# VectorE's program in an alternating order: searches, gate products and selection steps

## The chip, the cores and the metric

One core of a Trainium2 chip runs the whole program. The metric is the device time of one execution in microseconds (us). Three runs of the kernel before gave a median of 1894.53 us (1893.95 to 1898.67).

## The reference

Eight sequences of 1024 tokens, 128 channels, pass through three layers with residuals: half a feed-forward layer, an attention-like mixing layer, and half the same feed-forward layer again. The feed-forward layer picks experts by product keys and adds a small gated MLP:

```python
q = (hidden_states @ w_queries.T).reshape(b, t, 2, h, n)
sim = jnp.einsum('btphn,hkpn->pbthk', q, keys)          # 2 halves, 4 heads, 128 keys
sx, ix = jax.lax.top_k(sim[0], k)                       # k = 8
sy, iy = jax.lax.top_k(sim[1], k)
all_scores = (sx[..., :, None] + sy[..., None, :]).reshape(b, t, h, k * k)
scores, pos = jax.lax.top_k(all_scores, k)
indices = jnp.take_along_axis(all_idx, pos, axis=-1)    # of 2048 experts
ew = silu(einsum(hidden, down_embed[indices])) * softmax(scores)
experts_states = einsum(ew, up_embed[indices])
mlp = silu(hidden @ w_gate.T) * (hidden @ w_up.T) @ w_down.T
return mlp + experts_states
```

The mixing layer (cumulative sums of exp-weighted values between two matrix products) stands between the two feed-forward passes; the change does not touch it.

## The kernel before, in words

**Tiles and stages.** The 8192 tokens are 64 tiles of 128, in 16 blocks of four tiles. Each feed-forward pass walks the 16 blocks; nothing is gathered. All 2048 experts are evaluated for each token on TensorE (PE), and the chosen ones are weighted through a gate that PE builds from two one-hot matrices. Three blocks are in work at once: while block n is weighted and summed, block n+1 is searched and selected, and block n+2 is normalised and its first tile searched. Blocks 0 and 1 and the last two are written out, the rest is a hardware loop over pairs of blocks.

**VectorE (DVE)** runs one hand-written program per block (`body`), on these steps:
- `statistics`: mean and variance of block n+2 (`bn_stats` L897, `bn_aggr` L900, `veps` L902). GpSimd (POOL) then computes `rstd` (L821) and normalises in two steps (L827, L830).
- `search`: for one tile, MAX8 of eight key rows (four x rows, four y rows; L915), then their positions (L918; a MATCH_VALUE_LOAD and a FIND_INDEX8 each, the x rows on 24 candidates, the y rows on 128). ScalarE (ACT) has copied the keys out of PSUM into `sim`, which has two halves, and into `cand_x`.
- `select`: the pair sums `pair` (L925, L928), `step_x` (L931), MAX8 of 16 rows of pairs (`score`, L934), their positions (`pos`, L937), and a chain of small steps from there to `picked` (L942 to L966). `wexp` (L943) goes to ACT for its Exp.
- `spread`: the softmax weight and the two coordinates of each slot (`wsum` L973, its reciprocal L975, `ab` L978 and L985, `bclamp` L979, the weight L982), transposes (L987 to L989), copies in pairs (L992 to L998), the first one-hot `hot_a` (L1001) and its weighted forms `vw` (L1009, four instructions).
- `one_hot`: `hot_b` of one tile (L1024). `weigh`: `sg` times the gate of one tile, in two halves (L1035), the gate read from PSUM. `residual` (L1040).

DVE is in order. A `wait_ge` in front of an instruction holds it until a semaphore is up, and every instruction raises one when its result is written. A step that reads the result of the instruction just before it therefore waits for that write. In front of searches `wait_apart` puts the wait on a one-element memset (L214).

**The order per block, before:** one_hot(n,1); residual(n-1); statistics(n+2); weigh(n,0); search(n+1,1); one_hot(n,2); weigh(n,1); search(n+1,2); one_hot(n,3); search(n+1,3); weigh(n,2); select(n+1); weigh(n,3); search(n+2,0); spread(n+1); one_hot(n+1,0).

**The others.** PE, per block: sims of (n+1,2), experts down (n,1), gates(n,0), sims (n+1,3), gates(n,1), up (n,0), down (n,2), up (n,1), gates(n,2), down (n,3), the turn of block n+2, up (n,2), gates(n,3), sims (n+2,0), down (n+1,0), the MLP of n+1, sims (n+2,1), up (n,3). `gates` (L613) needs the one-hot of its tile; gates(n,0) and gates(n,1) need `vbd`, which SyncE's queue copies from `vw` by DMA in two parts, and each half of `gates` needs the product `sg` of the tile before, which frees its PSUM. `up` (L627) needs both halves of `sg`. ACT takes the results out of PSUM in the same order. POOL, per block: `rstd`, the two normalising steps, the low parts of the turned block (L834), and at the end the MLP's product of `act_g` and `act_u` (L870), once ACT has copied the last `act_u` (L758).

Of the kernel before, what the change touches and what calls it, by code (L numbers as in the profile page):

```python
# [26 lines left out]
P = 128  # L27
TPB = 4
# [15 lines left out]
def emit(nc, x, w_qkv_t, w_swiglu_t, w_out_t, w_queries, keys_t, down_t, up, w_gu_t, w_down_t, out):  # L44
# [5 lines left out]
    with ExitStack() as ctx:  # L50
# [197 lines left out]
        def bank(kind, j=0):  # L248
# [6 lines left out]
        steps = (["pairs_a", "pairs_b", "step_x"] + ["score"] * (TPB * H) + ["pos"] * (TPB * H)  # L255
                 + ["pos_2", "shifted", "bits", "pick_x", "rank_2", "prod_x", "pick_y", "prod_y", "half", "quarter",
                    "picked", "wsum", "winv", "a", "bclamp", "weight",
                    "b", "w_t", "a_t", "b_t", "w_hi", "a_2", "b_2", "w_lo", "hot_a"])
# [623 lines left out]
        def _(dve):  # L882
# [5 lines left out]
            def statistics(n, base):  # L888
# [9 lines left out]
                wait_apart(dve, stat_d, 9 * n + TPB)  # L898
                for t in range(TPB):
                    dve.bn_aggr(mv[:, t, :], stats[:, t, :]).then_inc(stat_d, 1)  # L900
                dve.wait_ge(stat_d, 9 * n + 8)
                dve.tensor_scalar(veps[:], mv[:, :, 1], LN_EPS, None, ALU.add).then_inc(stat_d, 1)  # L902

            def search(n, t):

                wait_apart(dve, sim_out, 8 * n + 2 * t + 2)
                views = []
                for m in range(t * H, (t + 1) * H):
                    views += [(cand_x[:, m, NA:], sim[:, t % 2, (m % H) * NK:(m % H + 1) * NK],
                               idx_x[:, m, 1:1 + K], cand_x[:, m, :])]  # L910
                for m in range(t * H, (t + 1) * H):
                    keys = sim[:, t % 2, (H + m % H) * NK:(H + m % H + 1) * NK]
                    views += [(top_y[:, m, :], keys, idx_y[:, m, :], keys)]
                for best, keys, _, _ in views:
                    dve.max(best, keys).then_inc(top_d, 1)  # L915
                wait_apart(dve, top_d, 64 * n + 16 * t + 2 * H)
                for best, _, where, among in views:
                    dve.max_index(where, best, among).then_inc(top_d, 1)  # L918

            def select(n):  # L920

                slots = TPB * H * K
                dve.wait_ge(top_d, 64 * n + 64)
# [7 lines left out]
                dve.tensor_tensor(step_x[:], idx_x[:, :, 1:1 + K], idx_x[:, :, 0:K], ALU.subtract).then_inc(tail_d, 1)  # L931
                wait_apart(dve, tail_d, at(n, "pairs_b"))
# [6 lines left out]
                by_rank = [P, slots, K // 2, 2]  # L939
                pick_x, pick_y = [by_pair(pick[:, s].rearrange("p m k i -> p (m k) i")) for s in range(2)]  # L940
                dve.wait_ge(tail_d, at(n, "pos"))
                dve.tensor_copy(pos_2[:], pos[:].rearrange("p m k -> p (m k)")[:, :, None].broadcast_to([P, slots, 2])).then_inc(tail_d, 1)  # L942
                dve.tensor_tensor(wexp[:], score[:], score[:, :, 0:1].broadcast_to([P, TPB * H, K]),  # L943
                                  ALU.subtract).then_inc(tail_d, 1)
# [24 lines left out]
            def spread(n, odd):  # L969

                flat = "p m k -> p (m k)"
                dve.wait_ge(exp_d, n + 1)
                dve.tensor_reduce(wsum[:], wexp[:], AX.X, ALU.add).then_inc(tail_d, 1)  # L973
                dve.wait_ge(tail_d, at(n, "wsum"))
                dve.reciprocal(wsum[:], wsum[:]).then_inc(tail_d, 1)  # L975

# [8 lines left out]
                dve.tensor_tensor(ab[:, 1, :], bclamp[:], picked[:, 1].rearrange(flat), ALU.max).then_inc(tail_d, 1)  # L985
                dve.wait_ge(tail_d, at(n, "b"))
                dve.transpose(w_t[:], wexp[:].rearrange(flat)).then_inc(tail_d, 1)  # L987
                dve.transpose(ab_t[:, 0, :], ab[:, 0, :]).then_inc(tail_d, 1)
                dve.transpose(ab_t[:, 1, :], ab[:, 1, :]).then_inc(tail_d, 1)  # L989
                twice = [P, TPB * GR, 2]  # L990
                dve.wait_ge(tail_d, at(n, "w_t"))
                dve.tensor_copy(w_2[:, 0], w_t[:, :, None].broadcast_to(twice)).then_inc(tail_d, 1)  # L992
                dve.wait_ge(tail_d, at(n, "a_t"))
                dve.tensor_copy(a_2[:], ab_t[:, 0, :, None].broadcast_to(twice)).then_inc(tail_d, 1)
                dve.wait_ge(tail_d, at(n, "b_t"))
                dve.tensor_copy(b_2[:, odd], ab_t[:, 1, :, None].broadcast_to(twice)).then_inc(tail_d, 1)
                dve.wait_ge(tail_d, at(n, "w_hi"))
                dve.tensor_tensor(w_2[:, 1], w_t[:, :, None].broadcast_to(twice), w_2[:, 0],  # L998
# [8 lines left out]
                def weighted(t0, t1, part):  # L1007
# [115 lines left out]
```

## Time and profile before

| | |
|---|---|
| median of three runs | 1894.53 us |
| the profiled execution | 1896.75 us |
| its span on the core | 1895.0 us |
| DVE busy | 1775.2 us, 94% |
| PE busy | 1617.4 us, 85% |
| ACT, POOL busy | 794.8 us, 351.0 us |
| mean granted TensorE clock | 0.963 of full |

The page gives one profiled execution: busy time by engine, the span in forty slices, the chain of waits that ended last, and the costliest groups. Times in the timeline count from the start of the span. The two feed-forward passes lie at about 60 to 830 us and 1100 to 1895 us, the mixing layer between them. A DVE instruction's time runs to the point where its result is written, so independent neighbours overlap a little in the timeline.

### The profile page before, as it was taken

What the parts mean: (1) busy time and instruction counts of PE and PEld (TensorE: products, weight loads), DVE (VectorE), ACT (ScalarE), POOL (GpSimd) and SP (SyncE); (2) the same over time, 40 slices, a digit from 0 to 9 for tenths busy, and PEclk for the clock granted to TensorE, in tenths of its full rate; (3) what the DMA queues carried; (4) which work ended last, traced back from release to release, by engine and by line L of the source; (5) the groups of instructions that cost most, each with busy time, mean ns of one, the idle gap of its engine ahead of it and who ended that gap; (6) DMA issues with size and microseconds to landing.
All of it is one profiled execution on the core that took longest, in us unless ns stands there. A gap on an engine that the chain in (4) does not pass through costs nothing.

```text
span 1895.0 us, 56943 instructions
## 1 busy us (share of the span) xinstructions
PE 1617.4 (85%) x21680; PEld 1439.4 (76%) x21680; DVE 1775.2 (94%) x7092; ACT 794.8 (42%) x1488; POOL 351.0 (19%) x304
## 2 busy tenths in 40 slices
PE   3898888888989899878888588898888888989897
PEld 1787777777878778877888477787777777878787
DVE  6999999999999999968888699999999999999995
ACT  3434433434444443325676244344433444434431
POOL 3111111111110111036565211111111101111100
PEclk8999999999999999999999789999999999999999
DMA  5111111111111000110000011111111110011111
GB/s 156 24 24 24 24 25 24 25 24 25 25 25 24 13 17 21 24 24 1 0 0 1 1 24 29 30 30 30 30 31 30 30 27 15 23 27 30 30 30 35
DMA packets 34120, 48.92 MB, mean 26 GB/s; under 512 B 4528, under 2 KB 14896, under 8 KB 33712
## 3 DMA queue, kind: packets, MB, share of 16 engines
q1 hardware_dynamic: 33840, 45.11, 9.9%
q8 instruction: 186, 3.05, 0.7%
q14 instruction: 94, 0.77, 0.1%
HBM read 7.34 MB, written 4.19 MB: 6 GB/s over the span
## 4 chain that ended last, share of the span: by engine, by line
DVE 73%; issue 14%; PE 8%; ACT 2%; DVEq 1%; POOL 1%; DMA 1%; SPq 0%; ACTq 0%; POOLq 0%
DVE sg L1035 11%; DVE hot_b L1024 10%; DVE idx_y L918 7%; DVE top_y L915 5%; DVE cand_x L915 4%; DVE idx_x L918 4%; DVE pos L937 4%; DVE vw L1009 3%; DVE score L934 2%; DVE hot_a L1001 2%; PE acc L627 2%; PE gate L347 2%; DVE stats L897 1%; DVE half L962 1%; DVE pick L958 1%
## 5 line engine op out<-in xcount | busy, mean ns | idle before, releaser
L627 PE MATMUL acc<-upw,sg 128*128 128x128 f32 x4096 | 483.0, 276 | 33.0 <-DVE sg L1035 33.0
L627 PEld LDWEIGHTS acc<-upw,sg 128*128 128x128 f32 x4096 | 469.5, 193 | 38.5 <-DVE sg L1035 38.4
L746 ACT ACTIVATE sg<-stream 128x512 f32<-128x512 f32 x512 | 304.5, 598 | 328.3 <-PE stream L591 301.5
L613 PE MATMUL gate<-vbd,hot_b 128*128 128x64 f16 x8192 | 287.7, 199 | 123.4 <-DMA vbd<-vw 65.1
L613 PEld LDWEIGHTS gate<-vbd,hot_b 128*128 128x128 f16 x8192 | 277.0, 102 | 145.8 <-issue 51.6
L589 PE MATMUL stream<-xs,down 128*128 128x128 f16 x2048 | 355.6, 220 | 24.3 <-ACT sim L740 23.8
L590 PE MATMUL stream<-xs,down 128*128 128x128 f16 x2048 | 355.2, 220 | 0.0
L591 PE MATMUL stream<-xs,down 128*128 128x128 f16 x2048 | 355.1, 220 | 0.0
L1035 DVE TENSOR_TENSOR sg<-sg,gate 128x1024 f32<-128x1024 f32 x256 | 300.0, 1213 | 28.7 <-PE gate L613 25.8
L1024 DVE TENSOR_TENSOR hot_b<-iota_b,b 128x4096 f16<-128x4096 f16 x128 | 289.1, 2279 | 0.0
L738 ACT COPY cand_x<-stream 128x64 f32<-128x64 f32 x128 | 26.6, 208 | 487.3 <-DVE idx_y L918 342.4
L589 PEld LDWEIGHTS stream<-xs,down 128*128 128x128 f16 x2048 | 201.9, 99 | 37.0 <-ACT sim L740 29.2
L590 PEld LDWEIGHTS stream<-xs,down 128*128 128x128 f16 x2048 | 201.9, 99 | 7.8 <-issue 0.6
L591 PEld LDWEIGHTS stream<-xs,down 128*128 128x128 f16 x2048 | 201.9, 99 | 0.0
L870 POOL TENSOR_TENSOR act_g<-act_g,act_u 128x1024 f32<-128x1024 f32 x32 | 76.4, 2388 | 478.4 <-ACT act_u L758 478.4
L740 ACT COPY sim<-stream 128x512 f32<-128x512 f32 x256 | 140.6, 593 | 1.2 <-PE stream L579 1.2
L918 DVE FIND_INDEX8 idx_y<-top_y,sim 128x8 uint16<-128x128 f32 x512 | 136.5, 285 | 0.0
L834 POOL TENSOR_TENSOR xs<-x_t,xs 128x512 f16<-128x512 f32 x32 | 37.5, 1172 | 520.0 <-ACT x_t L764 520.0
L577 PE MATMUL stream<-keyw,xs 128*128 128x512 f16 x256 | 101.7, 397 | 30.2 <-issue 17.8
L915 DVE MAX8 cand_x<-sim 128x8 f32<-128x128 f32 x512 | 111.1, 279 | 8.5 <-issue 7.2
L915 DVE MAX8 top_y<-sim 128x8 f32<-128x128 f32 x512 | 109.5, 276 | 0.0
L821 POOL TENSOR_TENSOR rstd<-veps,mhalf 128x4 f32<-128x4 f32 x32 | 32.2, 1008 | 380.0 <-DVE veps L902 380.0
(146 smaller groups left out, 2704.3 us busy)
## 6 DMA issues: line engine op xcount, KB each, us to landing
vbd<-vw SPq DMA_DIRECT2D x128, 192.0 KB, 3.8
vbd<-vw SPq DMA_DIRECT2D x128, 64.0 KB, 2.0
out<-x_all SPq DMA_DIRECT2D x16, 256.0 KB, 3.4
sg<-down_t SPq DMA_DIRECT2D x1, 1024.0 KB, 7.4
x_all<-x SPq DMA_DIRECT2D x1, 512.0 KB, 4.3
sg<-w_gu_t SPq DMA_DIRECT2D x1, 256.0 KB, 5.2
w_qkv<-w_qkv_t SPq DMA_DIRECT2D x1, 192.0 KB, 3.6
sg<-w_queries SPq DMA_DIRECT2D x1, 128.0 KB, 4.1
```

What stands on the lines that cost most here:

```text
L577: pe.matmul(o, xs[:, odd, 0, tok], keyw[:, 0, key], start=True, stop=False)
L589: pe.matmul(o, down[:, 0, e], xs[:, odd, 0, tok], start=True, stop=False)
L590: pe.matmul(o, down[:, 0, e], xs[:, odd, 1, tok], start=False, stop=False)
L591: mm = pe.matmul(o, down[:, 1, e], xs[:, odd, 0, tok], start=False, stop=True)
L613: mm = pe.matmul(o, hot_b[:, t % 2, g, :], vbd[:, t, :, g, part, :], start=(part == 0), stop=(part == 1))
L627: mm = pe.matmul(acc[:, t, :], sg[:, t % 2, a, :], upw[:, a, :], start=False, stop=(a == NA - 1))
L740: act.copy(sim[:, t % 2, j * 512:(j + 1) * 512], keys).then_inc(sim_out, 1)
L746: act.activation(sg[:, t % 2, 4 * j:4 * j + 4, :].rearrange("p a t -> p (a t)"), stream[:, bank(f"down {t}", j), :], ACT.Silu).then_inc(dn ...
L915: dve.max(best, keys).then_inc(top_d, 1)
L918: dve.max_index(where, best, among).then_inc(top_d, 1)
L1024: dve.tensor_tensor(by_pair(hot_b[:, t % 2]), by_pair(iota_b[:, None, :].broadcast_to([P, GR, P])), b_2[:, odd, t * GR:(t + 1) * GR, None, ...
L1035: dve.tensor_tensor(s, s, g, ALU.mult).then_inc(sg_d, 1)
```

## The change

DVE's program is cut into smaller steps, and the steps stand in another order. No arithmetic is added or left out. The other engines' programs are the same. The memsets that carried waits stay only where a block has nothing to put in their place (the first blocks of a pass); elsewhere the wait stands in front of an instruction of another step. The helpers `read_rows`, `aggregate`, `add_eps`, `best_x`, `best_y`, `where_x`, `where_y`, `pairs`, `halve`, `halve_again`, `join`, `sum_weights`, `weigh(n, t, h)` are the old code in pieces. In the selection `wexp` moves between `score` and `pos`, `step_x` between the scores and `wexp`:

```diff
-                wait_apart(dve, tail_d, at(n, "score"))
+                dve.wait_ge(top_d, 64 * n + 64)
+                dve.tensor_tensor(step_x[:], idx_x[:, :, 1:1 + K], idx_x[:, :, 0:K], ALU.subtract).then_inc(tail_d, 1)
+                dve.wait_ge(tail_d, at(n, "score"))
+                dve.tensor_tensor(wexp[:], score[:], score[:, :, 0:1].broadcast_to([P, TPB * H, K]),
+                                  ALU.subtract).then_inc(tail_d, 1)
                 for m in range(TPB * H):
                     dve.max_index(pos[:, m, :], score[:, m, :], pair[:, m, :]).then_inc(tail_d, 1)
...
                 dve.wait_ge(tail_d, at(n, "pos"))
                 dve.tensor_copy(pos_2[:], pos[:].rearrange("p m k -> p (m k)")[:, :, None].broadcast_to([P, slots, 2])).then_inc(tail_d, 1)
-                dve.tensor_tensor(wexp[:], score[:], score[:, :, 0:1].broadcast_to([P, TPB * H, K]),
-                                  ALU.subtract).then_inc(tail_d, 1)
                 dve.wait_ge(tail_d, at(n, "pos_2"))
                 dve.tensor_scalar(bits[:], pos_2[:], float(2 * K), 6.0, ALU.is_lt, ALU.mult).then_inc(tail_d, 1)
```

The calls of the new body in order, for a block in the loop (its conditions `cur`, `nxt` and `second` all true, and left out here; `where_y` with `h` stands for four calls):

```python
one_hot(n, 1, odd)
read_rows(n + 2, base)
sims_there(n + 1, 1)
residual(n - 1, base)
best_x(n + 1, 1)
best_y(n + 1, 1)
dve.wait_ge(stat_d, 9 * (n + 2) + TPB)
weigh(n, 0, 0)
aggregate(n + 2)
best_there(n + 1, 1)
weigh(n, 0, 1)
add_eps(n + 2)
where_x(n + 1, 1)
where_y(n + 1, 1, h)
sims_there(n + 1, 2)
one_hot(n, 2, odd)
best_x(n + 1, 2)
best_y(n + 1, 2)
weigh(n, 1, 0)
best_there(n + 1, 2)
weigh(n, 1, 1)
where_x(n + 1, 2)
where_y(n + 1, 2, h)
sims_there(n + 1, 3)
one_hot(n, 3, odd)
best_x(n + 1, 3)
best_y(n + 1, 3)
weigh(n, 2, 0)
pairs(n + 1)
where_x(n + 1, 3)
where_y(n + 1, 3, h)
pairs_there(n + 1)
weigh(n, 2, 1)
rank_pairs(n + 1)      # score, step_x, wexp, pos
pick_first(n + 1)      # pos_2, bits, pick_x, rank_2, prod_x, pick_y
weigh(n, 3, 0)
pick_second(n + 1)     # prod_y
weigh(n, 3, 1)
sims_there(n + 2, 0)
halve(n + 1)
best_x(n + 2, 0)
halve_again(n + 1)
best_y(n + 2, 0)
join(n + 1)
best_there(n + 2, 0)
sum_weights(n + 1)
where_x(n + 2, 0)
coordinates(n + 1)     # winv, a, bclamp, weight, b
where_y(n + 2, 0, 0)
to_slots(n + 1)        # a_t, w_t, b_t
where_y(n + 2, 0, 1)
store_twice(n + 1, 1 - odd)  # a_2, w_hi, b_2
where_y(n + 2, 0, 2)
first_hot(n + 1)       # hot_a, w_lo
where_y(n + 2, 0, 3)
weigh_hot(n + 1)       # vw
one_hot(n + 1, 0, 1 - odd)
```

The block before the last of a pass has no `n + 2`, the last has no `n + 1`; their steps then stand without those between them.

## Rows read from the trace of the kernel before

**Rows 1.** The page's forty slices of the span, DVE's busy tenths.

```profile
DVE  6999999999999999968888699999999999999995
```

**Rows 2.** Timeline of DVE (start us, us, ...): first one-hot of blocks 0 and 14.

```profile
59.27 2.29 DVE L1024 TENSOR_TENSOR hot_b<-iota_b,b 128x4096 f16<-128x4096 f16 x1
...
759.65 2.28 DVE L1024 TENSOR_TENSOR hot_b<-iota_b,b 128x4096 f16<-128x4096 f16 x1
...
1104.85 2.28 DVE L1024 TENSOR_TENSOR hot_b<-iota_b,b 128x4096 f16<-128x4096 f16 x1
...
1807.74 2.28 DVE L1024 TENSOR_TENSOR hot_b<-iota_b,b 128x4096 f16<-128x4096 f16 x1
```

**Rows 3.** Timeline of DVE through one block of the first pass.

```profile
408.97 4.49 DVE L1024 TENSOR_TENSOR hot_b<-iota_b,b 128x4096 f16<-128x4096 f16 x2
...
415.28 0.17 DVE L902 TENSOR_SCALAR veps<-mv 128x4 f32<-128x4 f32 x1
...
434.47 2.33 DVE L1035 TENSOR_TENSOR sg<-sg,gate 128x1024 f32<-128x1024 f32 x2
...
437.33 0.23 DVE L931 TENSOR_TENSOR step_x<-idx_x 128x128 f16<-128x128 uint16 x1
...
443.77 0.68 DVE L955 TENSOR_TENSOR pick<-rank,iota_k 128x1024 f16<-128x1024 uint16 x1
444.49 0.69 DVE L958 TENSOR_TENSOR pick<-pick,idx_y 128x1024 f16<-128x1024 f16 x1
...
450.70 0.09 DVE L918 MATCH_VALUE_LOAD idx_x<-cand_x 128x8 f32 x1
...
451.33 0.07 DVE L918 MATCH_VALUE_LOAD idx_y<-top_y,sim 128x8 f32 x1
...
452.37 0.27 DVE L973 TENSOR_REDUCE wsum<-wexp 128x16 f32<-128x128 f32 x1
...
452.84 0.16 DVE L978 TENSOR_SCALAR ab<-picked 128x128 f16<-128x128 f32 x1
...
458.77 2.28 DVE L1024 TENSOR_TENSOR hot_b<-iota_b,b 128x4096 f16<-128x4096 f16 x1
```

**Rows 4.** Groups of instructions by line (busy us, mean ns, idle before).

```profile
L214 DVE MEMSET carrier<- 128x1 f32 x368 | 21.7, 59 | 0.0
```

**Rows 5.** Timeline of POOL and DVE at the end of block 14, and at a `pair`.

```profile
797.88 2.35 POOL L870 TENSOR_TENSOR act_g<-act_g,act_u 128x1024 f32<-128x1024 f32 x1 [44.46 <-ACT act_u L758]
...
798.66 1.65 DVE L978 TENSOR_SCALAR ab<-picked 128x128 f16<-128x128 f32 x1
...
535.99 1.16 POOL L834 TENSOR_TENSOR xs<-x_t,xs 128x512 f16<-128x512 f32 x1 [17.34 <-ACT x_t L764]
...
536.63 0.79 DVE L925 TENSOR_TENSOR pair<-cand_x,top_y 128x256 f32<-128x256 f32 x1
```

**Rows 6.** Timeline of POOL and PE in the blocks from 409 us and 459 us.

```profile
416.51 1.04 POOL L827 TENSOR_TENSOR xn<-x_all,mv 128x512 f32<-128x512 f32 x1
...
440.56 2.03 PE L613 MATMUL gate<-vbd,hot_b 128*128 128x64 f16 x64
...
450.15 2.35 POOL L870 TENSOR_TENSOR act_g<-act_g,act_u 128x1024 f32<-128x1024 f32 x1 [11.05 <-ACT act_u L758]
...
491.37 2.00 PE L613 MATMUL gate<-vbd,hot_b 128*128 128x64 f16 x63
...
500.67 2.36 POOL L870 TENSOR_TENSOR act_g<-act_g,act_u 128x1024 f32<-128x1024 f32 x1 [10.76 <-ACT act_u L758]
```

**Rows 7.** Timeline of PE: gates(n,1) of two blocks, and gates(n,2) of the second.

```profile
417.27 3.47 PE L613 MATMUL gate<-vbd,hot_b 128*128 128x64 f16 x64 [2.45 <-DMA vbd<-vw]
...
516.84 2.07 PE L613 MATMUL gate<-vbd,hot_b 128*128 128x64 f16 x64 [2.10 <-DMA vbd<-vw]
...
529.60 1.97 PE L613 MATMUL gate<-vbd,hot_b 128*128 128x64 f16 x62
```

**Rows 8.** A stretch of the span (us; busy us by engine, PEclk, DMA).

```profile
417.20:420.70 3.50, 3.43 (x65) 3.43 (x65) 3.46 (x25) 0.00 (x0) 1.39 (x2) 0.54 0.00 0
```

More of the change, by code:

```diff
@@ L253, in emit @@
         N_CONST = 12
[L255 to L258, printed above, removed]
+        steps = (["pairs_a", "pairs_b"] + ["score"] * (TPB * H) + ["step_x", "shifted"] + ["pos"] * (TPB * H)
+                 + ["pos_2", "bits", "pick_x", "rank_2", "prod_x", "pick_y", "prod_y", "half", "quarter", "picked",
+                    "wsum", "winv", "a", "bclamp", "weight", "b", "a_t", "w_t", "b_t", "a_2", "w_hi", "b_2",
+                    "hot_a", "w_lo"])
         TAIL = len(steps)
@@ L897, in statistics, with aggregate, add_eps @@
                     dve.bn_stats(stats[:, t, :], x_all[:, (n - base) * TPB + t, :]).then_inc(stat_d, 1)
-                wait_apart(dve, stat_d, 9 * n + TPB)
+            def aggregate(n):
                 for t in range(TPB):
                     dve.bn_aggr(mv[:, t, :], stats[:, t, :]).then_inc(stat_d, 1)
+            def add_eps(n):
                 dve.wait_ge(stat_d, 9 * n + 8)
                 dve.tensor_scalar(veps[:], mv[:, :, 1], LN_EPS, None, ALU.add).then_inc(stat_d, 1)
[L904 to L918, printed above, removed]
@@ L920, in select, with statistics, keys_x, keys_y @@
-            def select(n):
-                slots = TPB * H * K
-                dve.wait_ge(top_d, 64 * n + 64)
+            def statistics(n, base):
+                read_rows(n, base)
+                wait_apart(dve, stat_d, 9 * n + TPB)
+                aggregate(n)
+                add_eps(n)
+            def keys_x(t):
+                return [sim[:, t % 2, h * NK:(h + 1) * NK] for h in range(H)]
+            def keys_y(t):
+                return [sim[:, t % 2, (H + h) * NK:(H + h + 1) * NK] for h in range(H)]
@@ L1042, in body @@
             def body(base, n, cur, nxt, second, odd):
+                measured = second and not is_lead(n, base)
                 if isinstance(n, int) and n == -1:
@@ L1046, in body @@
                     dve.tensor_tensor(wgu[:, 1, :], gu_stage, wgu[:, 0, :], ALU.subtract).then_inc(wsplit, 1)
[L1047 to L1067 removed]
+                if cur:
+                    one_hot(n, 1, odd)
@@ new lines, in body @@
+                if measured:
+                    aggregate(n + 2)
+                if nxt:
+                    best_there(n + 1, 1)
+                if cur:
+                    weigh(n, 0, 1)
+                if measured:
+                    add_eps(n + 2)
+                if is_final(n, base):
+                    mixing_step(mixing, -3)
+                if nxt:
+                    where_x(n + 1, 1)
+                    for h in range(H):
+                        where_y(n + 1, 1, h)
+                if nxt:
+                    sims_there(n + 1, 2)
```

163 lines of the change are left out of this document (118 added, 45 removed).

## The prediction

> **What bounds the kernel now.** The forty slices come first: in both feed-forward passes DVE is busy in every slice [rows 1]. So the passes cost what DVE's program costs per block, and I count in blocks. A pass has 14 blocks from the first one-hot of block 0 to that of block 14: 700.38/14 = 50.03 us in the first pass, 702.89/14 = 50.21 us in the second [rows 2], 50.12 us on average. These 28 blocks hold 1403 us of the span; the mixing layer, the last two blocks of a pass and the start are the rest.
>
> Then the timeline of one block [rows 3], 408.97 to 458.77 us, 49.80 us without interference. Two one-hots of 2.28 us [rows 2] take 4.49 us together [rows 3]: an independent instruction starts 0.08 us before its predecessor's end. The step at L958, which reads the result of L955, starts at 444.49 us, 0.04 us after L955's end at 444.45 us [rows 3]. A read of the neighbour's result thus costs 0.12 us. That is what the change goes after.
>
> The Trainium skill speaks against it: "VectorE: DVE Perf Modes", section "The DRAIN you can't avoid", has the next Vector instruction wait for the pipe to empty whether or not a semaphore stands between, so that waits cost nothing extra. By that the reordering would gain nothing; the rows just named disagree, and the trace decides. It stays as a rival.
>
> **What DVE gains.** In the code before I count 16 such neighbours per block: `bn_aggr`, `veps` and the first `sg` behind it, the positions of four searches, `pos`, `pos_2`, `prod_y`, `half`, `quarter`, `picked`, `winv`, `w_t`, the first `vw`. 16 x 0.12 = 1.92 us. The new order puts other work between all of them, except `pos` to `pos_2`, and it makes `bits` a neighbour of `pos_2`, since `wexp` no longer stands between: 2 x 0.12 = 0.24 us come back. Eleven memsets per block go (368 in the trace, 59 ns each [rows 4]); they run inside their neighbours' time, so they cost between nothing and 0.65 us per block. I take 0.015 us each, 0.17 us, near nothing because DVE shows no idle time at them. DVE alone would need 49.80 - 1.92 - 0.17 + 0.24 = 47.95 us per block.
>
> **What stands in the way: POOL.** Block 14 has no search between `select` and `spread`. There POOL's MLP product L870 runs from 797.88 to 800.23 us, and DVE's step `ab` (L978), started at 798.66 us, takes 1.65 us instead of 0.16 us and ends 0.08 us after POOL [rows 3, 5]. Likewise `pair` (L925) takes 0.79 us beside POOL's L834 and ends 0.27 us after it [rows 5]. So such a DVE step, met by a POOL step already running, stands until POOL is done. In the ordinary block before, L870 runs from 450.15 to 452.50 us [rows 6], under the index searches of tile (n+2,0), which go on at full pace until `wsum` at 452.37 us; `ab` comes at 452.84 us [rows 3]. The old order hid L870. The new one spreads those searches between the steps of `spread`, and `ab` comes earlier. The cycle is now a loop through PE, ACT and POOL, in three legs:
>
> 1. From a block's first one-hot to the end of the second half of weigh(n,2). Before: 408.97 to 436.80 us, 27.83 us [rows 3]. Six of the neighbours lie here (-0.72), four memsets (-0.06), and `pairs` moves ahead (+0.61: from 436.72, where it starts 0.08 us before the product's end, to `step_x` at 437.33 [rows 3]). 27.66 us. A new collision is added: `veps` starts POOL's chain, whose L827 ends 2.27 us after `veps` starts (415.28 to 417.55 [rows 3, 6]). In the new order `veps` is followed by 0.09 us of itself and eight index searches (450.70 to 452.37, 1.67 us [rows 3]), then the one-hot of tile 2. It meets L827 0.5 us before its end. The trace shows no one-hot so met; it loses between nothing and 0.5 us. I take 0.39, most of it, as `pair`, the nearest row, which outlasts POOL. 28.05 us.
> 2. From there through up(n,2), gates(n,3), the sims, experts and MLP of the next block and ACT's copies to L870's end. gates(n,3) start at 440.56 us, 3.76 us after the product's end [rows 3, 6]. L870 starts 9.59 us after gates in this block, 9.30 us in the next [rows 6]. In the first ACT is held by the Exp, which waits for `wexp`; in the next PE is later and ACT is free. The change moves `wexp` ahead of `pos`, so I take 9.30 and keep 9.59 as a bound. L870 itself is 2.36 us. 15.42 us.
> 3. From `ab` to the next block's first one-hot: 452.84 to 458.77, 5.93 us, less two neighbours (0.24), plus four y searches (451.33 to 452.37, 1.04 us) [rows 3]: 6.73 us. `ab` behaves as if started 0.08 us before L870's end.
>
> 28.05 + 15.42 - 0.08 + 6.73 = 50.12 us: the mean that the blocks have now. Of 1.9 us that DVE gains per block, `ab` gives nearly all back. Without L870, DVE would reach `ab` 14.8 us after the second half of weigh(n,2) starts (before: 435.59 to 452.84, 17.25 us [rows 3]; less the pair sums, four y searches, six neighbours net and four memsets: 0.61, 1.04, 0.72, 0.06). L870 ends 1.21 + 15.42 = 16.6 us after that start. The stall is 1.7 us, and any delay of DVE ahead of `ab` only shortens it.
>
> **PE's clock.** gates(n,1) took 3.47 us in one block and 2.07 us in another [rows 7]; in the slow one the granted clock was 0.54 [rows 8], mostly the lower level of 1.2 GHz, after PE had idled 2.45 us, against 2.10 us in the fast one [rows 7]. Today a slow gates(n,1) costs DVE nothing. In the new order eight MAX8 come ahead of weigh(n,0), so gates(n,1), which need that product's PSUM, start up to 0.8 us later and end about 11.1 us after the block's first one-hot. gates(n,2) start 10.7 us after that (518.91 to 529.60 [rows 7]), and half of them, 1.0 us, is ready at 22.8 us. DVE asks for it earlier than now, since the pair sums and eight index searches come between the halves of weigh(n,2): at 28.05 less two halves (2.33), 0.61 and 1.67, 23.4 us, against 434.47 - 408.97 = 25.5 [rows 3]. The margin is some 0.5 us. A slow gates(n,1) is 1.4 us longer, so it makes DVE wait 0.9 us. Bounds: in no block, or in all (25 us). I take a quarter of the 28, about 6 us, since the idle time ahead stays near the two shown.
>
> **What is hidden.** `veps` is 3.5 us later, its last reader is the turn on PE some 15 us on. The waits moved from memsets to a one-hot, `residual` or a half product ask for results that are a whole step old; the queue behind them is DVE's own next search, which needs the same results. The last y search of tile (n+2,0) frees `sim` later, just ahead of `vw`; ACT's next copy then lands about 1 us later, and PE's down(n,1) with it, in front of gates(n,0), where PE idles anyway. SyncE's DMAs follow `vw`, whose distance to the next one-hots is unchanged. If one of these covers were gone, the cost is up to 1 us per block, as for the slow clock.
>
> **The sum.** 28 x (50.12 - 50.12) + 6 us of clock, less about 2 us (an estimate: one block ahead of each pass loses some of its neighbours too, and block 14 stalls at `ab` before and after). +4 us on the profiled execution's 1896.75 us, which is its span of 1895.0 and 1.75 around it. It stands 2.2 us above the median, so 1898 us against 1894.53. The forecast is no change; 0.3%, 5.7 us, is about what can be told from none. Its own range is 1889 to 1900.
>
> **Rivals.**
> - POOL does not hold DVE: L870 falls free of `ab`, or is itself held. Then DVE's 47.95 + 0.39 us count: 28 x 1.78 = 50 us less, 1845 us. For it: `ab` is slow in few blocks today. Against: rows 5, and that L870 would start 0.6 us before `ab`. 0.12.
> - The loop holds but is shorter: the one-hot is not held, PE does not fall to the lower clock. About 49.65 us a block, 28 x 0.47 = 13 us less, 1881 us. 0.16.
> - Slower, one mechanism: gates(n,1), started late, fall to the lower clock in more blocks and weigh(n,2) waits. In half of them 13 us, in all 25: 1905 to 1918, say 1908 us. It decides from about 40% of the blocks. Longer idle time before gates(n,1) speaks for it; that the fast and the slow block shown idled nearly alike, for neither. 0.33.
> - The 0.12 us of a neighbour are not given back by other work between. Then leg 1 is 28.8 and leg 3 7.0: 51.1 us a block, 27 us more, 1921 us. 0.02, by rows 3. This is what the Trainium skill's section named above would make of it.
> - The change does not do what it says: two neighbours stay, and they are in the sum.
>
> **How the numbers follow.** The forecast has 0.37. Faster by over 0.3% is the first two rivals, 0.28; slower is the next two, 0.35. The range, 1872 to 1915, leaves out most of the first rival and the upper end of the third.
>
> **What would show it.** Right: `ab` at 1.5 to 1.8 us in most blocks, ending with L870; DVE's gaps gone but for `pos_2` and `bits`; the one-hot of tile 2 near 2.7 us; waits of `sg` on gates in a few blocks. Wrong: `ab` at 0.16 us in most blocks (then 1845), or `sg` waiting for gates in most (then 1908 or more).

## The result, and the profile after

The changed kernel takes 1915.29 us in the median (1913.5 to 1915.73) against 1894.69 us (1893.95 to 1898.67) for the kernel before: a ratio of 1.0103, 95% interval 1.0085 to 1.012. It is slower by 1%, clear of no change. The profiled execution took 1915.73 us, its span 1914.0 us, at a mean granted clock of 0.956 (before: 0.963).

First the blocks, as before [rows 2]: DVE's timeline, the two one-hots that begin block 0 and block 14 of each pass.

```profile
58.45 4.49 DVE L1090 TENSOR_TENSOR hot_b<-iota_b,b 128x4096 f16<-128x4096 f16 x2
...
772.33 4.49 DVE L1090 TENSOR_TENSOR hot_b<-iota_b,b 128x4096 f16<-128x4096 f16 x2
...
1114.72 4.49 DVE L1090 TENSOR_TENSOR hot_b<-iota_b,b 128x4096 f16<-128x4096 f16 x2
...
1828.21 4.49 DVE L1090 TENSOR_TENSOR hot_b<-iota_b,b 128x4096 f16<-128x4096 f16 x2
```

713.88/14 = 50.99 us and 713.49/14 = 50.96 us a block, 50.98 us on average against 50.12 us. 28 x 0.86 = 24 us lie here; the rest of the span is some 5 us shorter than before. Within a pass the blocks soon settle: from the fifth on nearly all take 51.13 to 51.16 us.

Next one such block, 466.59 to 517.72 us. In DVE's timeline these four rows are what is not full pace (the bracket gives the idle time ahead and what ended it):

```profile
478.14 2.69 DVE L1090 TENSOR_TENSOR hot_b<-iota_b,b 128x4096 f16<-128x4096 f16 x1
...
491.10 1.22 DVE L1100 TENSOR_TENSOR sg<-sg,gate 128x1024 f32<-128x1024 f32 x1 [1.04 <-PE gate L613]
...
497.04 0.57 DVE L967 TENSOR_TENSOR step_x<-idx_x 128x128 f16<-128x128 uint16 x1
...
509.60 1.56 DVE L1031 TENSOR_SCALAR ab<-picked 128x128 f16<-128x128 f32 x1
```

POOL's timeline of the same block says which step three of them met:

```profile
477.65 1.04 POOL L827 TENSOR_TENSOR xn<-x_all,mv 128x512 f32<-128x512 f32 x1
478.83 2.90 POOL L830 TENSOR_TENSOR xn<-xn,rstd 128x512 f32<-128x512 f32 x1
496.35 1.16 POOL L834 TENSOR_TENSOR xs<-x_t,xs 128x512 f16<-128x512 f32 x1 [14.62 <-ACT x_t L764]
508.73 2.35 POOL L870 TENSOR_TENSOR act_g<-act_g,act_u 128x1024 f32<-128x1024 f32 x1 [11.21 <-ACT act_u L758]
```

The one-hot of tile 2 meets L827 and takes 2.69 instead of 2.28 us; `step_x` meets L834, 0.57 instead of 0.23 us; `ab` meets L870 and stands until 511.16 us, 0.08 us after L870's end at 511.08 us. The fourth row is a wait: the first half of weigh(n,2) stands 1.04 us for gates(n,2). PE's timeline shows why these are late:

```profile
475.17 1.11 PE L613 MATMUL gate<-vbd,hot_b 128*128 128x64 f16 x32 [2.24 <-DVE sg L1100]
476.57 1.69 PE L613 MATMUL gate<-vbd,hot_b 128*128 128x64 f16 x32 [0.29 <-DVE sg L1100]
478.07 1.20 PE L624 MATMUL acc<-wdn,act_g 128*128 128x128 f32 x4
479.06 4.31 PE L627 MATMUL acc<-upw,sg 128*128 128x128 f32 x32
...
489.96 2.03 PE L613 MATMUL gate<-vbd,hot_b 128*128 128x64 f16 x64
```

After 2.24 us of idle PE does the first half of gates(n,1) in 1.11 us, but the second in 1.69 us, and up(n,0) behind it in 5.3 us where up(n,1) takes 4.2 us. The granted clock in stretches (stretch, its length, PE's busy time, PEclk, DMA) agrees: full 2.4 GHz, then mostly the lower level of 1.2 GHz, then full again.

```profile
475.17:476.30 1.13, 1.11 (x32) 1.00 0.03 7
476.57:478.26 1.69, 1.69 (x33) 0.58 0.00 0
478.26:481.00 2.74, 2.74 (x17) 0.63 0.00 0
481.00:483.40 2.40, 2.40 (x26) 1.00 0.03 7
```

How often: the groups of both lines over the whole run (busy us, mean ns | idle before us).

```profile
L1100 DVE TENSOR_TENSOR sg<-sg,gate 128x1024 f32<-128x1024 f32 x256 | 306.8, 1211 | 48.0 <-PE gate L613 48.0
L1090 DVE TENSOR_TENSOR hot_b<-iota_b,b 128x4096 f16<-128x4096 f16 x128 | 301.1, 2374 | 0.0
L1031 DVE TENSOR_SCALAR ab<-picked 128x128 f16<-128x128 f32 x32 | 47.5, 1486 | 0.0
```

`sg` waits 48.0 us for gates, in 31 places; before it was 25.8 us in 4 places, all in the last block of a pass. The last blocks now hold 20.6 us, again in 4 places. The other 27 places are new: 26.0 us in 26 of the 28 blocks, and 1.4 us in block 14 of the first pass. `ab` takes 1486 ns in the mean of 32, before 267 ns.

### The profile page after: what moved, and what is told of

It reads as the page before. It is cut to its first block, busy times and chain, and to the rows that moved or that the text cites. A ratio compares the mean times of both kernels' runs of the same rounds, so it can differ in the third digit from the quotient of the medians.

```text
span 1914.0 us, 56906 instructions
## 1 busy us (share of the span) xinstructions
PE 1636.5 (86%) x21680; PEld 1458.8 (76%) x21680; DVE 1788.1 (93%) x6760; ACT 799.8 (42%) x1488; POOL 401.7 (21%) x304
## 4 chain that ended last, share of the span: by engine, by line
DVE 45%; PE 36%; issue 12%; ACT 4%; DMA 1%; DVEq 1%; POOL 1%; SPq 1%; ACTq 0%; POOLq 0%
PE acc L627 17%; PE gate L613 7%; DVE hot_b L1090 6%; DVE sg L1100 5%; DVE idx_y L946 4%; DVE cand_x L928 3%; DVE vw L1073 3%; DVE top_y L933 3%; PE acc L624 2%; DVE idx_x L942 2%; PE gate L347 2%; DVE hot_a L1061 2%; PE stream L591 2%; PE stream L590 2%; PE stream L589 2%
## 5 line engine op out<-in xcount | busy, mean ns | idle before, releaser
L627 PE MATMUL acc<-upw,sg 128*128 128x128 f32 x4096 | 493.2, 280 | 8.9 <-DVE sg L1100 8.9
L627 PEld LDWEIGHTS acc<-upw,sg 128*128 128x128 f32 x4096 | 481.6, 197 | 14.8 <-DVE sg L1100 14.8
L1100 DVE TENSOR_TENSOR sg<-sg,gate 128x1024 f32<-128x1024 f32 x256 | 306.8, 1211 | 48.0 <-PE gate L613 48.0
L1090 DVE TENSOR_TENSOR hot_b<-iota_b,b 128x4096 f16<-128x4096 f16 x128 | 301.1, 2374 | 0.0
L870 POOL TENSOR_TENSOR act_g<-act_g,act_u 128x1024 f32<-128x1024 f32 x32 | 75.5, 2361 | 435.2 <-ACT act_u L758 435.2
L834 POOL TENSOR_TENSOR xs<-x_t,xs 128x512 f16<-128x512 f32 x32 | 37.0, 1156 | 418.8 <-ACT x_t L764 418.8
```

Of the source, the lines that this page charges most:

```text
L627: mm = pe.matmul(acc[:, t, :], sg[:, t % 2, a, :], upw[:, a, :], start=False, stop=(a == NA - 1))
L1090: dve.tensor_tensor(by_pair(hot_b[:, t % 2]), by_pair(iota_b[:, None, :].broadcast_to([P, GR, P])), b_2[:, odd, t * GR:(t + 1) * GR, None, ...
L1100: dve.tensor_tensor(s, s, g, ALU.mult).then_inc(sg_d, 1)
```

## The experiments

Each is an edit of the changed kernel unless another is named. The mean block comes from the one-hots as above ((first pass + second pass)/28); the median block is that of the 28 single lengths, read in the same way. Ratios are to the kernel before on the same chip.

| kernel | time us | ratio to before (95%) | mean block us | median block us |
|---|---|---|---|---|
| before | 1894.69 | | 50.12 | 50.17 |
| changed | 1915.29 | 1.0103 (1.0085 to 1.012) | 50.98 | 51.14 |
| weigh(n,0) early | 1904.68 | 1.0038 (1.0028 to 1.0048) | 50.40 | 50.23 |
| PE kept busy | 1890.4 | 0.9967 (0.9954 to 0.9979) | 50.05 | 50.00 |
| product early | 1860.5 | 0.9794 (0.9765 to 0.9823) | 49.02 | 49.06 |
| product and weigh(n,0) early | 1856.25 | 0.9781 (0.9756 to 0.9806) | 48.73 | 48.80 |
| first half of the change alone | 1878.11 | 0.9907 (0.9891 to 0.9924) | 49.54 | 49.30 |
| second half alone | 1903.9 | 1.0043 (1.0026 to 1.0059) | 50.48 | 50.56 |
| all collisions, first try | 1881.79 | 0.9926 (0.9909 to 0.9942) | 49.66 | 49.58 |
| the same, PE busy | 1870.93 | 0.9867 (0.985 to 0.9883) | 49.53 | 49.57 |
| product early, PE busy | 1848.71 | 0.9735 (0.9714 to 0.9755) | 48.64 | 48.28 |
| all collisions, second try, PE busy | 1834.84 | 0.9668 (0.9652 to 0.9684) | 48.25 | 47.92 |
| before, PE busy | 1894.37 | 0.9976 (0.9962 to 0.999) | 50.16 | 50.22 |
| changed, longer block | 1932.45 | 1.0191 (1.0174 to 1.0208) | 51.11 | 51.20 |

The stretch between the passes (block 14's first one-hot to block 16's) took 341 to 352 us in these executions, 342.4 in the changed kernel's, with no order that the edits explain. Whole times carry that; the blocks do not.

### weigh(n,0) ahead of the MAX8

```diff
+weigh(n, 0, 0)
+aggregate(n + 2)
+weigh(n, 0, 1)
 best_x(n + 1, 1)
 best_y(n + 1, 1)
-weigh(n, 0, 0)
-aggregate(n + 2)
 best_there(n + 1, 1)
-weigh(n, 0, 1)
 add_eps(n + 2)
```

> Both halves of weigh(n,0) stand ahead of the eight MAX8 of tile (n+1,1) again, as in the kernel before; all else is as in the changed kernel. Theory (the MAX8 make gates(n,1) late, and what follows them falls to the lower clock): gates(n,1) start about 0.9 us and their second half about 1.4 us earlier, gates(n,2) start 20 us or less behind the first of two one-hots' second (21.2 now), the 1.04 us for which weigh(n,2) waits in each block go, `ab` stays at 1.5 us. The block takes 51.15 - 1.04 + 0.12 (veps now follows the last MAX8 directly) = 50.2 us, the run 1915.3 - 28 x 0.92 = 1889 us (1885 to 1894). Rival (PE's chain is too long for the new order wherever gates(n,1) start): weigh(n,2) still waits 0.6 us or more, 1903 us or more.

1904.68 us in the median, 1900.32 us in the profiled execution. That one shows the mechanism of the theory: 18 of its 28 blocks take 50.15 to 50.24 us (50.2 expected), gates(n,2) start 19.8 us behind the second one-hot in most, and weigh(n,2) waits in 5 of the 28 blocks only; most of the waiting that is left lies in the last blocks of the passes:

```profile
L1100 DVE TENSOR_TENSOR sg<-sg,gate 128x1024 f32<-128x1024 f32 x256 | 305.1, 1204 | 25.8 <-PE gate L613 25.5
```

But nine blocks, seven of them in the second pass, take 50.48 to 51.77 us, and the time lies in the rival's range. The theory's sum also began from 51.15 us, the settled block, where the mean is 50.98 us. So the early start takes most of the wait away, not all of the loss, and this run alone doesn't settle it.

### PE kept busy ahead of gates(n,1)

```diff
 if cur:
+    wait(pe, res_d, n)
+    for i in range(9):
+        pe.matmul(acc[:].rearrange("p t d -> p (t d)"), xs[:, odd, 0, 0:P], keyw[:, 0, 0:512], start=True, stop=True)
     gates(n, 1)
```

> Nine more matmuls of 128x512 on PE between the sims of tile (n+1,3) and gates(n,1), whose results are overwritten unread; they take up most of PE's 2.24 us of idle time there. All else is as in the changed kernel, gates(n,1) are ready to start no earlier. Theory (the lower clock is what makes the late gates cost): the second half of gates(n,1) takes about 1.0 us instead of 1.69, up(n,0) about 4.4 us instead of 5.3, gates(n,2) start some 1.6 us earlier, the wait of 1.04 us goes; 51.15 - 1.04 = 50.11 us a block, 1915.3 - 29 = 1886 us (1883 to 1891). Rival (the late start alone does it, the clock does not matter): gates(n,2) move by under 0.5 us, weigh(n,2) waits 0.5 us or more, 1901 us or more.

1890.4 us, as the theory had it. Its profiled execution took 1899.26 us, of which 9 us lie between the passes (351.4 against 342.4 us); its blocks take 50.00 us in the median. PE's timeline of one block, then DVE's groups:

```profile
466.04 2.35 PE L613 MATMUL gate<-vbd,hot_b 128*128 128x64 f16 x64 [0.38 <-DVE sg L1104]
468.22 0.69 PE L624 MATMUL acc<-wdn,act_g 128*128 128x128 f32 x4
468.75 3.74 PE L627 MATMUL acc<-upw,sg 128*128 128x128 f32 x32
...
479.08 2.03 PE L613 MATMUL gate<-vbd,hot_b 128*128 128x64 f16 x64
```

```profile
L1104 DVE TENSOR_TENSOR sg<-sg,gate 128x1024 f32<-128x1024 f32 x256 | 304.6, 1202 | 27.3 <-PE gate L613 27.3
L1035 DVE TENSOR_SCALAR ab<-picked 128x128 f16<-128x128 f32 x32 | 54.1, 1689 | 0.0
```

gates(n,1) start as late as in the changed kernel (6.4 to 6.5 us behind the second one-hot), but up(n,0) takes 4.3 instead of 5.3 us and gates(n,2) start 1.6 us earlier. The wait is gone although the late start is still there: the lower clock is what makes the late gates cost. `ab` is held longer, 1689 ns, since DVE comes to it earlier; this stall and the one-hot's 0.4 us are the large losses left in the block.

The same matmuls in the kernel before, as a cross-check:

> The kernel before with the nine unread matmuls ahead of gates(n,1). Theory (in the old order the lower clock in gates(n,1) costs DVE nothing, since weigh(n,2) comes 2.3 us later): the time stays within 0.3% of before, 1890 to 1901 us. Rival (the lower clock cost the old order as well, so that the new one only shows it): 1885 us or less.

0.9976: inside the 0.3%, though the interval reaches to 0.9962. In this trace gates(n,1) go at full pace in all 28 blocks, where they were slow in 7 of the kernel before, and the mean block is no shorter (50.16 against 50.12 us). In the old order the lower clock costs little, if anything.

### POOL's product at the start of the block

```diff
 def body(base, n, cur, nxt, second, odd):      # POOL
+    if cur:
+        pool.wait_ge(mlp_out, 4 * n + 4)
+        wait(pool, res_d, n)
+        g = act_g[:, odd].rearrange("p c t -> p (c t)")
+        pool.tensor_tensor(g, g, act_u[:].rearrange("p c t -> p (c t)"), ALU.mult).then_inc(mlp_d, 1)
...
-    if nxt:
-        pool.wait_ge(mlp_out, 4 * n + 8)
-        g = act_g[:, 1 - odd].rearrange("p c t -> p (c t)")
-        pool.tensor_tensor(g, g, act_u[:].rearrange("p c t -> p (c t)"), ALU.mult).then_inc(mlp_d, 1)
```

> POOL's product L870 of block n+1 moves from the end of block n to the start of block n+1, behind the residual there, so that it runs under MAX8, weigh(n,0) and index searches; all else is as in the changed kernel. Theory (L870 holds `ab` and gives back what DVE gains): `ab` takes 0.2 us instead of 1.56, the wait of weigh(n,2) stays at 1.0 us, no DVE step beside the moved L870 becomes slower, a block takes 51.15 - 1.4 = 49.75 us, the run 1915.3 - 39 = 1876 us (1872 to 1882). Rival (the end of the block waits for PE and ACT anyway, L870 only shows it): another wait of 1 us or more takes the place of the stall, 1905 us or more. Second rival (the held step moves with L870): MAX8, weigh or the statistics lengthen by over 1 us.

1860.5 us, more than the theory's 39 us. The moved product (POOL's timeline) runs beside MAX8 and the first half of weigh(n,0), which is no longer for it (1.21 us); `ab` (DVE's) is free:

```profile
602.60 2.35 POOL L859 TENSOR_TENSOR act_g<-act_g,act_u 128x1024 f32<-128x1024 f32 x1 [24.93 <-DVE x_all L1106]
```

```profile
603.92 1.21 DVE L1101 TENSOR_TENSOR sg<-sg,gate 128x1024 f32<-128x1024 f32 x1
...
638.16 0.16 DVE L1032 TENSOR_SCALAR ab<-picked 128x128 f16<-128x128 f32 x1
```

Blocks with the full wait of weigh(n,2) take 49.7 us, the 51.15 - 1.4 expected. What the theory missed is that with another block length the wait is shorter in some blocks and gone in others; those without take 48.28 us. Between this run's 48.28 us and the 50.00 us of the run before, neither with a wait, lies the product's whole price: 1.72 us a block. (With the matmuls in both, further down, the difference is the same.)

Both moves together, the edits as above:

> Both edits together: weigh(n,0) ahead of the MAX8, and POOL's product at the start of the block. Theory (two separate causes that add): 51.15 - 0.92 - 1.4 = 48.83 us a block, 1915.3 - 65 = 1850 us (1845 to 1858); DVE then waits for nothing but the one-hot's 0.4 us beside L827. Rival (PE's or ACT's chain is next): a new wait of DVE in most blocks, 1862 us or more.

1856.25 us, inside the theory's range, and 48.73 us a block. Against the product alone, the waits of `sg` for gates fall from 40.3 to 29.8 us and the mean block by 0.3 us. The two runs' ratios to before overlap in their intervals, though: the blocks of the profiled executions show that the two gains nearly add (0.58 and 1.96 us alone, 2.25 us together), the whole times do not.

The two smallest edits together, the product early and PE kept busy, as above:

> The changed kernel with the two smallest edits that remove its two losses: POOL's product at the start of the block, and nine unread matmuls of 128x512 ahead of gates(n,1). Theory (the two losses are separate): every block takes the 48.28 us that the blocks without a wait had in the run with the product alone, against 49.03 us on average there: 1860 - 21 = 1840 us (1835 to 1848). Rival (with the shorter block the matmuls are in PE's way, or the wait is not the clock's): weigh(n,2) still waits in a third of the blocks or more, 1850 us or more.

1848.71 us, just above the theory's range. 19 of the 28 blocks take the expected 48.28 us or less. The others, in the second pass every other block, are late at another place. PE's timeline and granted clock ahead of gates(n,0) in one of them:

```profile
1668.40 0.39 PE L577 MATMUL stream<-keyw,xs 128*128 128x512 f16 x1 [3.49 <-issue]
```

```profile
1666.00:1668.00 2.00, 0.00 (x0) 1.00 0.23 58
1668.00:1670.00 2.00, 1.60 (x7) 0.86 0.39 96
1670.00:1672.00 2.00, 2.00 (x21) 0.50 0.93 183
```

PE has stood 3.49 us with no wait that the profile shows, then goes at 0.50 of its clock. gates(n,0) start 6.45 us behind the block's first one-hot, against 2.53 us in the block before, and the block takes 50.63 us. What the standstill costs of this and what the clock, no run separates.

### One half of the change alone

First half: the new order up to the pair ranking, then the old one.

```diff
 rank_pairs(n + 1)
 pick_first(n + 1)
+pick_second(n + 1); halve(n + 1); halve_again(n + 1); join(n + 1)
 weigh(n, 3, 0)
-pick_second(n + 1)
 weigh(n, 3, 1)
...
+search(n + 2, 0)
+spread(n + 1, 1 - odd)
```

> Only the first half of the change: the new order up to the pair ranking, behind it the old one (selection steps in a row, weigh(n,3), the whole search of tile (n+2,0), then the steps of spread). Theory: with the whole search ahead of `ab`, POOL's L870 ends about when `ab` starts, so `ab` takes 0.2 to 0.5 us; the first leg is that of the changed kernel, 28.05 us, plus the wait for gates of up to 1.04 us where the clock falls; then DVE needs 436.80 to 458.77 less 0.61 of the trace before = 21.36 us. 49.4 to 50.45 us a block against 50.98 us, the mean of the changed kernel: 1871 to 1900 us, 1886 if half the blocks fall. Rival (L870 holds `ab` in any order): `ab` at 1.3 us or more, 1905 us or more.

1878.11 us; `ab` takes 354 ns in the mean. Blocks take 49.30 us where gates(n,1) stay at the full clock; eight of the 28 take 50.1 to 50.4 us, where they fall. The old tail hides the product, so what the first half saves arrives.

Second half: the old order up to the pair ranking, then the new one.

```diff
-pairs(n + 1); where_x(n + 1, 3); where_y(n + 1, 3, h); weigh(n, 2, 1); rank_pairs(n + 1)
+search(n + 1, 3); weigh(n, 2, 0); weigh(n, 2, 1); select_pairs(n + 1)
 pick_first(n + 1)      # with wexp behind pos_2 again
 weigh(n, 3, 0)
 pick_second(n + 1)
 weigh(n, 3, 1)
```

> Only the second half of the change: the old order up to the pair ranking, then the new one (halves of weigh(n,3), the search of tile (n+2,0) and the steps of spread alternate). Theory: no wait of weigh(n,2) for gates and no held one-hot, but `ab` held for 1.2 to 1.5 us in each block; legs 27.83 + 15.4 to 15.7 + 6.73 = 49.9 to 50.2 us a block, the kernel before's 50.12: 1888 to 1898 us, no change against before although ten neighbours go. Rival (L870 holds `ab` only because the new front comes later): `ab` at 0.3 us, 48.7 us a block, 1855 us.

1903.9 us, some 6 us above the theory's range and 0.43% slower than before. `ab` is held as expected, 1502 ns in the mean. The leg in front is longer than expected: in the block with these rows of ACT's and POOL's timelines, weigh(n,2) ends at 490.46 us and L870 16.18 us later (15.4 to 15.7 expected; 15.7 to 16.5 in the blocks of this run).

```profile
496.35 0.31 ACT L774 ACTIVATE wexp<-wexp 128x128 f32<-128x128 f32 x1 [5.28 <-DVE wexp L1000]
...
502.98 1.23 ACT L758 COPY act_u<-stream 128x512 f32<-128x512 f32 x2
```

```profile
504.29 2.35 POOL L870 TENSOR_TENSOR act_g<-act_g,act_u 128x1024 f32<-128x1024 f32 x1 [13.29 <-ACT act_u L758]
```

ACT stands 5.28 us for `wexp`, does the Exp and only then copies: the old place of `wexp`, behind `pos`, makes L870 late, and L870 holds DVE. By these rows moving `wexp` forward was a part of the change that paid; no run moves it alone.

### All collisions taken away

First try: both moves, and `veps` between the halves of weigh(n,0), so that POOL's chain would be over before the one-hot; `step_x` behind `pos`, a half of weigh(n,3) between `pos_2` and `bits`.

```diff
 residual(n - 1, base)
+aggregate(n + 2)
+weigh(n, 0, 0)
+add_eps(n + 2)
+weigh(n, 0, 1)
 best_x(n + 1, 1)
 best_y(n + 1, 1)
```

> Both causes and the smaller collisions taken away: POOL's product at the start of the block; statistics and weigh(n,0) ahead of the MAX8, veps between its halves, so that POOL's chain runs under weigh and searches; step_x behind `pos`, a half of weigh(n,3) between pos_2 and bits, wsum between quarter and picked. Theory: the 48.6 us a block of the run with both edits less 0.42 (one-hot), 0.12 (veps), 0.24 (pos_2, bits) and 0.31 (step_x) = 47.5 us, 1856 - 31 = 1825 us (1818 to 1838). Rival (PE, ACT and POOL need 48.5 us a block by themselves): DVE waits for them by what it gains, 1845 us or more.

> As the run before (both causes and the smaller collisions taken away) with the nine matmuls of 128x512 ahead of gates(n,1) whose results nobody reads. Theory: weigh(n,0) is early, so gates(n,1) have slack; the matmuls take away the blocks in which weigh(n,2) still waits at the lower clock, 0 to 10 us less than without them, and a steadier period. Rival: they take PE's time that the shorter block has not, and gates(n,1) start behind them: 5 us more or worse.

The second of these has the nine matmuls in addition. 1881.79 and 1870.93 us: the theory fell, and half of the reason is a collision of the known kind. The one-hot is back at 2276 ns in the mean, but the settled block is 49.57 us. POOL's and DVE's timelines:

```profile
360.38 2.35 POOL L859 TENSOR_TENSOR act_g<-act_g,act_u 128x1024 f32<-128x1024 f32 x1 [25.55 <-DVE x_all L1109]
```

```profile
360.44 1.19 DVE L1104 TENSOR_TENSOR sg<-sg,gate 128x1024 f32<-128x1024 f32 x1
361.55 1.21 DVE L908 TENSOR_SCALAR veps<-mv 128x4 f32<-128x4 f32 x1
```

`veps`, four elements a row and 0.17 us elsewhere, takes 1.21 us: it meets the moved product. That is 1.0 of the 2.1 us by which the settled block misses the expected 47.5 us. In the second run's trace 0.36 us more lie ahead of `residual`, which now stands behind the wait for the statistics, and 0.26 us at a wait of weigh(n,3) for gates; the rest is not traced. The matmuls bring 10.9 us here, as expected within a microsecond.

Second try: `veps` between the MAX8 of x and of y, POOL's L830 behind the one-hot, `step_x` between `pos_2` and `bits`.

```diff
 best_x(n + 1, 1)
+add_eps(n + 2)
 best_y(n + 1, 1)
...
     pool.wait_ge(xm0_d, m + 1)                 # in normalise, ahead of L830
+    wait(pool, hot_d, behind)                  # 4 * n + 3
```

> As the run with the product early and the nine matmuls, and in addition: veps between the MAX8 of x and of y, where the moved product is over; POOL's second step of normalise (L830) waits for the one-hot of tile 2 to be done, so that the one-hot meets no POOL step; step_x between pos_2 and bits, where POOL's L834 is over. Theory (a DVE step of this kind is held by whatever POOL step it meets; the run before last met the product with veps, 1.2 instead of 0.17 us): 48.28 - 0.4 (one-hot) - 0.3 (step_x) - 0.12 (bits) = 47.45 us a block, 1840 - 23 = 1817 us (1812 to 1830). Rival (PE, ACT and POOL alone need about 48.3 us): DVE waits by what it gains, 1836 us or more.

1834.84 us, 0.9668 of the kernel before, faster than both kernels, if 5 us above the theory's range. POOL's timeline of one block and DVE's:

```profile
544.00 2.37 POOL L864 TENSOR_TENSOR act_g<-act_g,act_u 128x1024 f32<-128x1024 f32 x1 [24.94 <-DVE x_all L1111]
...
548.28 1.04 POOL L831 TENSOR_TENSOR xn<-x_all,mv 128x512 f32<-128x512 f32 x1
551.96 1.04 POOL L835 TENSOR_TENSOR xn<-xn,rstd 128x512 f32<-128x512 f32 x1 [2.64 <-DVE hot_b L1096]
```

```profile
547.08 0.14 DVE L913 TENSOR_SCALAR veps<-mv 128x4 f32<-128x4 f32 x1
549.62 2.26 DVE L1096 TENSOR_TENSOR hot_b<-iota_b,b 128x4096 f16<-128x4096 f16 x1
```

POOL holds no DVE step of this block any more. It still takes 48.78 us, since weigh(n,2) waits 0.56 us for gates; the median block is 47.92 us. Of the 0.82 us expected below 48.28 us, 0.36 came: the one-hot's. `step_x` was hardly held in the shorter block, and with it gone `wexp` follows `score` directly, which costs what `bits` saved.

### A longer block

```diff
 def first_hot(n):
     dve.wait_ge(tail_d, at(n, "a_2"))
+    dve.tensor_tensor(half[:], ranks[:, :, 0:K // 2], ranks[:, :, K // 2:K], ALU.add)
```

> The changed kernel with 0.61 us more of DVE work in each block: the step `half` is done a second time ahead of the first one-hot of spread, where nothing hides it. Question: why nearly every block of the changed kernel meets the lower clock in gates(n,1), while the run with only the first half of the change, whose gates(n,1) start as late, meets it in about half. Theory (the length of the block decides: at 51.15 us the place where the clock falls moves by only 0.05 us from one block to the next, so the blocks stay in it): with longer blocks the place moves by about 0.6 us a block and leaves gates(n,1) in a third of the blocks or more; those need 50.0 + 0.61 us, the others 51.15 + 0.61; the run takes 1915.3 + 17 - 10 or more, 1905 to 1925 us. Rival (in the new order the idle time ahead of gates(n,1) alone makes the clock fall in each block): every block takes 51.76 us, 1915.3 + 17 = 1932 us (1928 to 1936).

1932.45 us lies in the rival's range, but its blocks do not. 28 x (51.11 - 50.98) is 3.6 of the 17 us; 10.0 us lie between the passes and 3.9 us behind the second. The settled block is 51.20 us, neither the 51.76 us of the rival nor the theory's mixture; and no settled block leaves the lower clock. Both fell. DVE's timeline at three blocks in a row, PE's gates(n,1) in the first two, and the wait of weigh(n,2):

```profile
1585.89 4.48 DVE L1092 TENSOR_TENSOR hot_b<-iota_b,b 128x4096 f16<-128x4096 f16 x2
...
1637.10 4.48 DVE L1092 TENSOR_TENSOR hot_b<-iota_b,b 128x4096 f16<-128x4096 f16 x2
...
1688.29 4.48 DVE L1092 TENSOR_TENSOR hot_b<-iota_b,b 128x4096 f16<-128x4096 f16 x2
```

```profile
1594.48 3.56 PE L613 MATMUL gate<-vbd,hot_b 128*128 128x64 f16 x64 [2.73 <-DVE sg L1102]
...
1645.68 3.56 PE L613 MATMUL gate<-vbd,hot_b 128*128 128x64 f16 x64 [2.29 <-DVE sg L1102]
```

```profile
1609.86 1.22 DVE L1102 TENSOR_TENSOR sg<-sg,gate 128x1024 f32<-128x1024 f32 x1 [0.50 <-PE gate L613]
```

0.61 us of work was added, the wait fell from 1.04 to 0.50 us, and the block grew by 0.05 us.

## Why the prediction was right or wrong

**The loop through `ab` held, to 0.1 us.** In the block shown, leg 1 runs from 466.59 to 495.71 us (the end of the second half of weigh(n,2), 494.50 + 1.21): 29.12 us, the predicted 28.05 plus the wait of 1.04 us. Leg 2 ends with L870 at 511.08 us: 15.37 us (15.42 predicted). Leg 3, from 0.08 us before that to 517.72 us, is 6.72 us (6.73). With the wait gone (PE kept busy) the block is 50.00 us, predicted 50.12. The stall of `ab` was put at 1.7 us; taking L870 away gave 1.72 us. So the gain of the reordering is real and went where the prediction said: the first rival (POOL does not hold DVE) is out, and so is the fourth. That one was the Trainium skill's, "VectorE: DVE Perf Modes", section "The DRAIN you can't avoid", by which waiting for the neighbour's result costs nothing extra. With L870 out of the way the new order needs 48.28 us where the old one needs 49.80, so the trace does not agree with that. The same section adds, and the prediction left it out, "A next op that is not held starts earlier"; with this the trace agrees: independent neighbours start 0.08 us before the end of the step ahead [rows 2, 3].

**The one-hot's collision** was put at 0.39 us between 0 and 0.5; it measured 2.69 - 2.28 = 0.41 us. **The neighbours left**, `pos_2` and `bits`, are the gaps that remain, 0.12 us each. Not listed was `step_x` meeting L834 (0.34 us); it lies ahead of `ab`, so it only shortened the stall.

**What failed is one term: "I take a quarter of the 28, about 6 us".** The place was right (gates(n,1), weigh(n,2)), the price nearly (0.9 predicted, 1.04 us measured in the settled blocks), and the bounds named it: in no block, or in all (25 us). It was in nearly all: 26.0 us of waits, in 26 of the 28 blocks. The blocks grew by 24 us where the sum had 6, and the rest of the span shrank by 5 us where it had 2. These 15 us make 1898 into 1913; the 2 us left are less than the stretch between the passes varies by. It is the third rival, which was given 0.33 and 1905 to 1918 us. The forecast of no change (1889 to 1900 us) missed, and 1915.29 us lies at the very end of the stated range, 1915.

The reason given for a quarter, that "the idle time ahead stays near the two shown", is the faulty step. The two rows shown [rows 7] were not typical of the kernel before. There PE idled 0.23 to 1.54 us ahead of gates(n,1) in 16 of the 28 blocks, and in none of these did they take longer than at full pace; it idled 1.98 to 2.75 us in 12, and in 7 of these they did. One of the 16 in PE's timeline:

```profile
166.25 2.04 PE L613 MATMUL gate<-vbd,hot_b 128*128 128x64 f16 x64 [0.80 <-DMA vbd<-vw]
```

In the changed kernel PE idles 2.02 to 2.97 us in 27 of the 28, and 26 of these are slow. So more blocks have the long idle time, and more of those that have it are slow. The idle time alone doesn't decide: with the product moved early PE idles 2.22 to 2.97 us in 25 blocks, and 17 are slow. Nor does the late start: in the run with the first half of the change gates(n,1) start as late, but PE idles 2.01 us or more in 12 blocks only; 8 of these are slow, and none of the other 16.

**The waits that were called hidden** (`veps` later, the last y search later, SyncE's DMAs) show no new wait in the settled blocks.

## What to carry to other kernels

When an in-order engine is freed of small stalls, ask which other engine's loop the block then closes on, and add up that loop's legs before counting the gain: here 1.9 us a block were won and 1.7 us handed to a POOL step that the old order had hidden. Held here were steps that combine two operands from SBUF (the one-hot, `step_x`, `pair`) and tensor_scalar steps (`ab`, `veps`), however small (`veps`, 128x4, lost 1 us): they should not stand where a POOL step may be under way. MAX8, index searches and products with a PSUM operand lost nothing there. And after such a change look again at idle gaps on TensorE that were harmless: a loop that has lost its slack pays for the lower clock behind them. The share of blocks that will pay is to be counted over all blocks: two of 28 gave a false one here.

## What the runs showed of the hardware that was not expected

**The block settles with the clock.** In the changed kernel the place at which the clock falls hardly moves from block to block. Here is the second half of gates(n,1) in blocks 9, 11 and 13 (PE's timeline):

```profile
527.71 1.64 PE L613 MATMUL gate<-vbd,hot_b 128*128 128x64 f16 x32 [0.29 <-DVE sg L1100]
...
630.01 1.55 PE L613 MATMUL gate<-vbd,hot_b 128*128 128x64 f16 x32 [0.29 <-DVE sg L1100]
...
732.31 1.11 PE L613 MATMUL gate<-vbd,hot_b 128*128 128x64 f16 x32 [0.29 <-DVE sg L1100]
```

It shrinks by some 0.05 us a block, until in block 13 gates(n,1) go at full pace; that block takes 50.01 us, the others 51.15. With 0.61 us of work added the place stands still and the block is 51.20 us, block after block: the wait behind the slower PE takes up what DVE has to spare, so added work costs next to nothing there. In the kernel before and the runs without the matmuls whose mean block was 48.7 to 50.5 us, the fall wandered and hit 7 to 17 of the 28 blocks. That this settling is why nearly every block fell fits all of these rows, but the longer idle time ahead of gates(n,1) stands beside it, and no run here moves the clock's fall by itself. So it is not shown.

**Holding works both ways.** POOL's L830, 1.04 us alone, takes 2.90 us in the changed kernel: it comes 0.69 us after the one-hot has begun and ends 0.90 us behind it. The Trainium skill, "SBUF — State Buffer", section "SBUF: two separate sides", has the two engines share a port pair: a POOL instruction, and a DVE one in a two-port mode or with two inputs from SBUF, keep it for the whole instruction if they start first, and the other is blocked. The trace agrees for `step_x` and for this row: the one-hot starts inside L827 and L830 inside the one-hot, and each lost most of what was left of the other's time (0.41 of 0.55 us, 1.86 of 2.00 us). It agrees that MAX8 and the products with PSUM, with one input from SBUF each, lose nothing. `ab` and `veps` have one input; they were held, and no row shows whether they run in a two-port mode.

**Open** is what makes the stretch between the passes vary between 341 and 352 us, and why PE stands at every other block of the second pass in the shorter kernels.
